# Unread products of the identity in TensorE's order, at the waits that the kernel's own plan expects to be longest

**Trace summary.** One profiled execution on the slowest core, in us unless ns is written; L12 is line 12 of the kernel. 1 busy time (PEld: TensorE's weight loads), 2 busy tenths in 40 slices (PEclk: granted clock), 3 DMA queues, 4 the chain that ended last, 5 costly groups with the idle time before them and its releaser, 6 DMA issues.

```text
span 911.5 us, 16352 instructions
## 1 busy us (share of the span) xinstructions
PE 803.1 (88%) x5494; PEld 626.5 (69%) x5494; DVE 618.8 (68%) x1697; ACT 385.5 (42%) x673; POOL 352.5 (39%) x350
## 2 busy tenths in 40 slices
PE   3269998994989899999899999999889899998797
PEld 2159997794969798887466667666556688764464
DVE  5544447772876357634999787776996499887942
ACT  1024444441533345432345545455433376644432
POOL 2670034027501561323763232213168400067663
PEclk9999998997999989999899999999999799999999
DMA  9933121013201330321321211111111233143151
GB/s 317 351 105 116 54 64 47 13 35 119 62 13 41 98 98 20 120 81 61 89 83 36 77 43 59 51 45 35 36 59 44 63 92 91 48 136 107 49 176 57
DMA packets 77288, 75.02 MB, mean 82 GB/s; under 512 B 6836, under 2 KB 60372, under 8 KB 77208
## 3 DMA queue, kind: packets, MB, share of 16 engines
q1 hardware_dynamic: 64808, 58.02, 20.5%
q0 software_dynamic: 6144, 12.60, 4.8%
q10 hardware_dynamic: 6256, 3.36, 1.3%
HBM read 52.72 MB, written 21.23 MB: 81 GB/s over the span
## 4 chain that ended last, share of the span: by engine, by line
PE 65%; DVE 15%; issue 6%; POOL 5%; DMA 4%; ACT 3%; SPq 1%; DVEq 0%; ACTq 0%; POOLq 0%
PE pg L942 7%; PE pu L942 7%; PE py L970 7%; PE py L1032 6%; POOL sorted_x L1424 5%; PE pexp L1102 2%; PE pmax L1077 2%; PE pg L881 2%; PE pu L881 2%; PE pexp L1104 2%; PE pc L1117 2%; PE pmax L1079 2%; PE pg L883 2%; PE pg L882 2%; PE pu L883 2%
## 5 line engine op out<-in xcount | busy, mean ns | idle before, releaser
L1448 POOL TENSOR_TENSOR hid<-hid,wbc 128x512 f32<-128x512 f32 x96 | 123.4, 1290 | 208.5 <-DVE hid L1762 185.2
L1650 DVE TENSOR_TENSOR f_hid<-pu,f_gt 128x512 f32<-128x512 f32 x92 | 63.4, 689 | 101.3 <-PE pu L942 84.5
L1250 ACT ACTIVATE f_gt<-pg 128x512 f32<-128x512 f32 x92 | 55.0, 597 | 149.1 <-PE pg L942 149.0
L942 PE MATMUL pg<-xT,w_room 128*128 128x128 f32 x736 | 104.4, 288 | 2.7 <-ACT xT L1233 2.7
L970 PE MATMUL py<-wf,f_hid 128*128 x736 | 99.6, 279 | 7.7 <-DVE yb L1657 7.6
L942 PE MATMUL pu<-xT,w_room 128*128 128x128 f32 x736 | 101.8, 283 | 2.2 <-DVE f_hid L1650 1.7
L942 PEld LDWEIGHTS pg<-xT,w_room 128*128 128x128 f32 x736 | 96.4, 203 | 7.2 <-ACT xT L1233 4.2
L970 PEld LDWEIGHTS py<-wf,f_hid 128*128 128x128 f32 x736 | 91.7, 195 | 9.4 <-issue 8.7
L942 PEld LDWEIGHTS pu<-xT,w_room 128*128 128x128 f32 x736 | 93.8, 198 | 5.7 <-issue 5.0
L1435 POOL DMA_INDIRECT yk<-sorted_y,slots x64 | 62.8, 982 | 81.1 <-DMA sorted_y<-yb 63.4
L1424 POOL DMA_INDIRECT sorted_x<-n_tm,slots x64 | 65.3, 1021 | 57.9 <-DVE slots L1618 39.4
(11 more groups left out here) (309 smaller groups left out, 1672.0 us busy)
## 6 DMA issues: line engine op xcount, KB each, us to landing
wbc<-w_scr SPq DMA_DIRECT2D x96, 256.0 KB, 3.2
xb<-sorted_x SPq DMA_DIRECT2D x31, 256.0 KB, 3.1
wf<-in_wf SPq DMA_DIRECT2D x8, 768.0 KB, 11.3
sorted_y<-yb SPq DMA_DIRECT2D x20, 256.0 KB, 2.3
sorted_x<-mpad ACTq DMA_DIRECT2D x2, 1472.0 KB, 17.0
sorted_s<-yb SPq DMA_DIRECT2D x11, 256.0 KB, 2.3
w_in<-in_wg SPq DMA_DIRECT2D x4, 512.0 KB
sorted_x<-mpad SPq DMA_DIRECT2D x1, 1536.0 KB, 9.2
```

The source lines that it names most:

```text
L942: last = nc.tensor.matmul(bank[:, f * P:(f + 1) * P], wcur[:, n % 2, k, f * P:(f + 1) * P], of_block(n), start=True, stop=True)
L1250: nc.scalar.activation(f_gt[:, n % 2, :], pg[0][:, :], ACT.Silu).then_inc(f_silud, 1)
L1448: nc.gpsimd.tensor_tensor(hid[:, n % 4, :], hid[:, n % 4, :], wbc[:, n % 4, :], ALU.mult).then_inc(weighted, 1)
L1650: tt(f_hid[:, n % (FLAG + 1), :], pu[0][:, :], f_gt[:, n % 2, :], ALU.mult).then_inc(f_muld, 1)
```

**Starting point.**

- median of three runs: 914.87 us
- the profiled execution's own time: 913.36 us
- its span: 911.5 us
- TensorE matmul (PE) busy: 803.1 us, 88%
- TensorE weight load (PEld) busy: 626.5 us, 69%
- VectorE (DVE) busy: 618.8 us, 68%
- ScalarE (ACT) busy: 385.5 us, 42%
- GpSimd (POOL) busy: 352.5 us, 39%
- mean granted TensorE clock: 0.965
- chain that ended last: PE 65%, DVE 15%, issue 6%, POOL 5%, DMA 4%, ACT 3%

**Computes.**

```python
x = x + 0.5 * L0_ffn(layernorm(x))    # F1: 8 experts, hidden 512, top 2: silu(x Wg) * (x Wu), then Wd
x = x + L0_attn(layernorm(x))         # A: a gated recurrence over time (minGRU in log space), 192 wide
x = x + 0.5 * L0_ffn(layernorm(x))    # F2: the same weights as F1
x = x + 0.5 * L1_ffn(layernorm(x))    # G1: 16 experts, hidden 128, top 4 out of 2 of 4 groups, biases
x = x + L1_attn(layernorm(x))         # B: 16 heads of 8, causal, with linear position biases
x = x + 0.5 * L1_ffn(layernorm(x))    # G2 (S2 for chunks 0 and 1): the same weights as G1
```

**Change tried.** After the plan is made, `filled` walks TensorE's order once. Where the expected start of a piece is at least 2.6 us behind the expected end of the one before, and that end lies past 52 us of the plan, it puts a piece `warm` in between. Its length is the expected wait less 1.0 us, divided by 0.24 us a product. It writes to the bank that, by the plan, was freed longest ago and isn't taken since, and which the kernel's `take` no longer has to wait for afterwards. Each product is `ident` (128x128 float32) by `ident` into 128 columns. By the plan there are four such waits.

```diff
+LONG, LEFT, PRODUCT = 2.6, 1.0, .24
+WARM = {}
+
+
+def filled(order, end):
+    out, given, holder, last = [], {}, {}, None
+    for e in order:
+        for piece in order[e]:
+            for x in banks(GIVES, piece):
+                given.setdefault(x, []).append(end[piece])
+    for piece in order["PE"]:
+        starts = end[piece] - HOP - PE_LEN[piece[0]]
+        if last and last > BEGINS["wf"] + 20. and starts - last >= LONG:
+            ended = [(max([at for at in given[x] if at <= last], default=0.), x) for x in "cbahuvgy"
+                     if holder.get(x, 0.) <= max([at for at in given[x] if at <= last], default=0.)]
+            if ended:
+                k = ("warm", len(WARM))
+                WARM[k[1]] = (max(ended, key=lambda b: last - b[0])[1], int((starts - last - LEFT) / PRODUCT))
+                out.append(k)
+        out.append(piece)
+        for x in banks(TAKES, piece):
+            holder[x] = starts
+        last = end[piece] - HOP
+    return dict(order, PE=out)
+
+
 ORDER, THOUGHT = place()
+ORDER = filled(ORDER, THOUGHT)
...
+            def warm(k):
+
+                token, many = WARM[k]
+                name, bank = dict(a=("pa", pa), b=("pb", pb), c=("pc", pc), y=("py", py), g=("pg0", pg[0]), h=("pg1", pg[1]),
+                                  u=("pu0", pu[0]), v=("pu1", pu[1]))[token]
+                if name in freed:
+                    pe.wait_ge(*freed.pop(name))
+                for _ in range(many):
+                    nc.tensor.matmul(bank[:, 0:P], ident, ident, start=True, stop=True)
```

More of the change, by code:

```diff
@@ L1201, in s_down @@
                 last.then_inc(s_dmm, 1)
-            mine = dict(s_logits=s_logits, s_count=s_count, s_wturn=s_wturn, s_b2=s_b2, s_xturn=s_xturn, s_gate=s_gate,
+            mine = dict(warm=warm, s_logits=s_logits, s_count=s_count, s_wturn=s_wturn, s_b2=s_b2, s_xturn=s_xturn, s_gate=s_gate,
                         s_up=s_up, s_down=s_down, ln_turn=ln_turn, f_logits=f_logits, f_count=f_count, f_xturn=f_xturn, f_gate=f_gate, f_up=f_up,
```

**Outcome.** The kernel needs nearly the same time, 0.41% less.

The kernel with the change takes 909.26 us, the median of 20 runs (901.95 to 916.82), and the kernel before, measured beside it in as many, 914.06 us. The ratio is 0.9959, with a 95% interval of 0.9940 to 0.9977: 0.4% faster. The ratio leaves out slow runs (916.82 us of the change, and one of 2472.99 us of the kernel before, whose others lie between 908.50 and 918.12 us), and it is not the quotient of the medians: they are 4.8 us apart, while 0.41% of 914.06 us is 3.7 us. On another chip the ratio is 0.9971 (0.9950 to 0.9992), which is 2.7 us. The mean granted clock over the runs of the change is 0.976 on both chips; over the runs of the kernel before that stood beside the experiments it is 0.965 and 0.964, and 0.965 in its profiled execution.

The account below looks back on a forecast made before the run. TensorE was taken to bound the kernel in most stages (busy 88% of the span, 65% of the chain). Four waits were worth 10 to 12 us; half counted, 5.5 us less, gave 909.4 us, range 904.0 to 914.5 us.

Parts of the forecast that it names:

- a lower loss of clock behind the waits: TensorE behind its few long waits after 52 us: products change the granted clock, not the waits; 5.5 us less in all.
- What the products cost: Unread products inside TensorE's waits: about 0.22 us each, nothing on the path if they end before what is waited for.
- The rival: Plan expects 3 to 10 us waits TensorE lacks or has shorter; products delay ready work 1 to 2 us each: 918 us; slower 0.11.
- Which four waits: TensorE after 52 us: two waits for loaded rows, two for the copy of py, one of 4.1 us for a gate; four priced.
- The 10 to 12 us won on TensorE: Four waits on TensorE: 3.3 us for the long one, 1.5 to 3.5 us for each shorter one, together 10 to 12 us.
- the 3.3 us for the long wait: Behind the 10.81 us wait: 7.3 us until full clock at about 230.7 us, less 0.7 us idle, shrink by half.
- Half of it reaches the end: Whole kernel: of 10 to 12 us won on TensorE half is counted, 5.5 us, as waits may miss or take time back.
- waits for scatters, gates or VectorE: TensorE's next waits behind the filled ones: part of the time won is handed back there; no separate size given.

**Why the prediction was right, and which terms were off.**

The forecast was 909.4 us (904.0 to 914.5), by a lower loss of clock behind the waits; measured were 909.26 us, 4.8 us less than the 914.06 us of the kernel before beside it (ratio 0.9959, 0.9940 to 0.9977), where 5.5 us less than 914.87 us were forecast. By that ratio the gain is 3.7 us, and by the one on another chip (0.9971) 2.7 us. The main cause is the one forecast: with the unread products TensorE's granted clock, which before fell to half (a PEclk of 0.50) at each of four waits (3.37, 10.81, 4.24 and 4.25 us long), stays full (1.00) behind the first and the third in the two profiled executions of the change, and is at half for a shorter time behind the other two (3.4 us behind each, where it was 13.6 and 10.2 us). With the same four places but one product in each, the kernel took 913.44 us (ratio 1.0011 to the kernel before) at a mean clock of 0.964, against 909.26 us and 0.976 with all 70. Where the time went can be read section by section between 54 and 440 us: 8.0 us less of TensorE work lost at half clock, 5.4 us less time, of which 4.95 us lie behind the first filled wait (means of two executions each). That the total came so near is in part luck: less work was won on TensorE than forecast, and a larger share of it arrived in these executions.

- **What the products cost.** The prediction took 0.22 us a product and nothing on the path. The 40 products in the 10.81 us wait take 8.9 us plus 0.2 us for the tail of the last (80 records in 9.10 us), and 1.96 us of that wait are left. At all four places there is idle time left (1.83, 1.96, 0.90 and 2.73 us), so none delayed ready work. The rival, waits that the plan expects and TensorE doesn't have, did not happen: all four are real waits of 3.37 to 10.81 us.
- **Which four waits.** The prediction listed five and priced four, without saying which one falls out. It is the 4.1 us wait for a gate near 440 us, which got no products and still takes 4.06 us after the change. The other four lost 2.7, 3.2, 1.6 and 3.6 us of work before, 11.1 us in all, within the 10 to 12 us of the estimate.
- **The 10 to 12 us won on TensorE: mis-sized.** They are 8.0 us, from 11.3 lost before to 3.25 with the change (means of two executions each). Behind these 10 to 12 us, and behind the 3.3 us for the long wait among them, stands the term that the clock stays full at all four places and all of the lost work comes back. It was the author's estimate, and no run shows it. What the runs show is this. Behind the first and the third place, with 1.83 and 0.90 us left idle (1.52 and 0.90 us in the other execution), nothing was lost in either execution of the change. Behind the long (10.81 us) wait the clock fell in both, after 1.96 or 2.08 us and another 0.69 us of idle around four short transposes, and 1.7 or 1.5 us of work were still lost; behind the 4.25 us wait, with 2.73 or 2.65 us left idle, 1.7 and 1.6 us were. At these two places more was left idle than the plan's 1.0 us, so what 1.0 us would have done there was not shown. With the long wait filled alone, 1.89 and 0.69 us of idle in one execution cost nothing. So the 3.3 us estimated for the long wait were a ceiling, and in the executions of the change half came. (The window from 230 to 231 us, with a clock of 0.74, puts the return to full clock at about 230.5 and not 230.7 us; the estimate is then 3.2 us, which is what was lost.)
- **"Half of it reaches the end": about right, and in part for the reason given.** Of the 8.0 us, 4.95 arrived in the sections, and 4.8, 3.7 or 2.7 us by the medians and the two ratios: between a third and six tenths. The prediction named waits for scatters, gates or VectorE that would take time back, and this can be seen at one place. Behind the first three places 6.1 us of work were won and 4.9 us of time. Behind the fourth 2.0 us were won and 0.1 us of time: two new waits for VectorE's f_hid, 1.46 and 0.50 us in the profiled change, take it back. (f_hid is the product of gate and up; it reads the PSUM bank `pu`, and the kernel lets TensorE write the next up product to that bank only behind it.) VectorE's timeline there:

```profile
319.96 0.35 DVE L1702 SCALAR_TENSOR_TENSOR x<-yk,gates,x 128x128 f32<-128x128 f32 x1 [3.61 <-DMA yk<-sorted_y,slots]
...
320.62 0.68 DVE L1688 TENSOR_TENSOR f_hid<-pu,f_gt 128x512 f32<-128x512 f32 x1
```

  The f_hid that frees the bank stands in VectorE's order behind the sum of gathered rows, and VectorE sat idle for 3.61 us for that gather. GpSimd's timeline shows the gathers at their own pace: in the kernel before they begin 1.25 to 1.29 us apart while TensorE is at half clock (321.77 to 325.58 us) and 1.24 to 1.26 us apart behind that at full clock, and 1.24 to 1.44 us apart in the change:

```profile
314.44 0.98 POOL L1473 DMA_INDIRECT yk<-sorted_y,slots  x1 [7.66 <-DMA sorted_y<-yb]
315.72 0.96 POOL L1473 DMA_INDIRECT yk<-sorted_y,slots  x1 [0.30 <-issue]
```

  They begin 3.5 us behind the transposes in both kernels (314.44 less 310.96 us; before, 321.77 less 318.26 us), so a faster TensorE meets them earlier. In the second execution of the change the wait for f_hid comes later, 1.39 us long, where f_hid stands behind a sum of gathered rows (1.88 us of idle for the gather) and the statistics of the layer norm:

```profile
330.69 1.13 PE L980 MATMUL pu<-xT,w_room 128*128 128x128 f32 x8 [1.39 <-DVE f_hid L1688]
```

  The reading rests on two executions, and no run changed VectorE's order to test it. That TensorE is the bound otherwise is borne out by adding work: twelve more products behind each of the four waited pieces, 9.3 us of work, made the kernel 11 to 13 us slower than the change (920.25 us), not 5.
- **How much of the wait must be filled.** With half of the products at each place the kernel took 912.08 us (ratio 1.0018), no gain. The clock fell in the idle second part of the long wait, near 218 us, and 3.6 us of work were lost behind the long wait as against 3.2 before.
- **What stays open.** Filling the long wait alone gave a ratio of 0.9990 (0.9966 to 1.0014), the three short ones alone 0.9976 (0.9948 to 1.0003). The shares can't be told apart with these runs. In the one profiled execution of each, 4.8 and 1.3 us of work were won between the first rows and the gate product near 440 us (of 11.3 lost before), and that part took 386.2 and 386.3 us, where the kernel before took 386.1 and, with one product at each place, 387.4 us. With the long wait alone filled, the next wait for rows grew from 4.25 to 5.28 us. Why the four filled together give time and the parts hardly any stays open too.

**What to carry to other kernels.**

Where TensorE bounds a kernel and stands idle at a known place (3.4 to 10.8 us at the four places here), price the wait twice: its length, and what is lost at half clock behind it (1.6 to 3.6 us here), which the windows give as busy time times (1 - clock). Unread products that left 0.9 to 2.7 us of each wait idle won 8.0 of 11.3 us of the second part here; half of them gave no time (ratio 1.0018). Then look at what the pieces behind it wait for next: here the faster engine waited 1.46 us for an f_hid behind gathers that kept their own pace. In this kernel 2.7 to 4.8 us came of 8.0 us of work won, and where only part of the waits was filled the traced stretch was hardly shorter, so the work won is a ceiling and not a forecast of the time.

**What the runs showed of the hardware that I had not expected.**

- After 9.1 us of unbroken products, a wait of 1.96 us, four transposes and 0.69 us of idle, the granted clock fell to half; in another execution (the long wait alone), with 1.89 and 0.69 us, it did not.
- The clock can fall well behind a filled wait: with the three short waits filled it fell near 156.7 us, 15.5 us after the work behind the first of them had begun at full clock, and with the same idle time there it stayed full in the profiled execution of the change.
- The same code differs by this from one execution to the next. Behind the 440 us mark nothing was changed, and that part still took 467.4 us in one profiled execution of the change and 472.4 us in the other, 471.6 us before and 475.1 us with one product each. A sum over the windows of 2 us from 520 us on puts the work lost there at 8.0, 10.7, 9.4 and 12.9 us in the same order: the more work at half clock, the longer it took. Over all eight traces this holds only loosely: with half of the products it is 470.1 us at 10.8 us lost, and with twelve more products behind each piece 476.0 us at 11.3 us lost. So an effect of 0.4% is hard to see in the total of one execution, and sections between the same instructions show more of it.
